# Inverting blocks of 8 as a product of three factors instead of two doubling levels, in a chunked delta-rule kernel

## The chip, the cores and the metric

The kernel runs on one core of one Trainium2 chip. The metric is the device time of one execution in microseconds (us). TensorE multiplies matrices into PSUM, VectorE, ScalarE and GpSimd work on elements, and each engine runs its own list in order; a wait holds up everything behind it on that engine.

## The reference

Two transformer layers on 4 sequences of 512 tokens, width 256. What the change touches is the attention of the first, a gated delta rule with 32 value heads of 128 by 128 state:

```python
def step(Sm, inp):
    q_, k_, v_, g_, b_ = inp
    Sm = Sm * jnp.exp(g_)[..., None, None]
    kv = jnp.einsum('bhk,bhkv->bhv', k_, Sm)
    delta = (v_ - kv) * b_[..., None]
    Sm = Sm + jnp.einsum('bhk,bhv->bhkv', k_, delta)
    o = jnp.einsum('bhk,bhkv->bhv', q_, Sm)
    return (Sm, o)
_, o = jax.lax.scan(step, S0, (qt, kt, vt, gt, bt))
```

The output is gated by silu(z), normalised and projected. A mixture of 64 experts, a second attention and a second mixture follow.

## The kernel before

The scan over tokens is done in chunks of 128. One step handles one chunk c (of 4) of one key head kh (of 16), which has two value heads, for all 4 sequences: 64 steps, written out for TensorE. Within a chunk the recurrence is a linear system with a unit lower triangular matrix of 128 by 128 per value head and sequence, so each step inverts 8 such matrices. They are inverted by doubling: blocks of 1 become blocks of 2, 4, 8, 16, 32 (levels 1 to 5, of which 1 to 4 work on the 32 by 32 diagonal blocks, four to a matrix), then 64 and 128.

A level from 1 to 4 is a round trip between engines. level_x on TensorE (line 790) multiplies the masked block M by the inverse so far, Dc; inverse_copy on ScalarE (line 1116) brings the product from PSUM; level_y on TensorE (line 799) multiplies it by the transposed inverse DTc; level on VectorE (lines 1368 and 1370) subtracts the result from Dc and transposes it for the next level. A visit of TensorE is 32 matmuls of 32 by 32. GpSimd makes the four masked blocks M (line 1540) from ATc, and first_level on VectorE (lines 1360 to 1362) the inverses of blocks of 2.

The other work of a step is laid between these visits by hand, in the function step of each engine. It belongs to two chunks at once: the projections (project, project_z), keys and products of chunk c, and the output of chunk c - 1: solve, within (line 886), outputs on VectorE (line 1400), gated on GpSimd (line 1568), out_squares on ScalarE (line 1140), row_scales on VectorE (line 1432 and a Newton iteration), normed on GpSimd, turn_out on TensorE (line 903), and project_out a step later. An expert of the mixture runs in between in four small pieces. Semaphores count each kind of event, and wait(engine, name, kh, c, n) waits for the n-th event of that step.

Of the kernel before, what the change touches and what calls it, by code (L numbers as in the profile page):

```python
# [48 lines left out]
class Chain:  # L49
# [29 lines left out]
def layernorm_and_gates(nc, A, R, adram, xnbuf, xbuf, routes):  # L79
# [7 lines left out]
    with ExitStack() as ctx:  # L87
# [277 lines left out]
        def _(pool):  # L365
# [50 lines left out]
LEVELS = 5  # L416
BLK = 32
# [3 lines left out]
             compact=4, masked=2, dd=5, inv_mm=8, xs=4, hh=1)  # L421
# [5 lines left out]
DSTEPS = 116  # L427
# [8 lines left out]
def heads_and_experts(nc, A, R, adram, xnbuf, xbuf, ybuf):  # L436
# [15 lines left out]
    with ExitStack() as ctx:  # L452
# [263 lines left out]
        def _(pe):  # L716
# [332 lines left out]
        def _(act):  # L1049
# [135 lines left out]
            def step(kh, c):  # L1185
# [1102 lines left out]
```

## Time and profile before

| | |
|---|---|
| median of 3 runs | 3049.07 us (3046.72 to 3059.27) |
| the profiled execution's own time | 3051.55 us |
| its span in the trace | 3049.7 us |
| TensorE busy | 2741.8 us, 90% |
| VectorE, ScalarE, GpSimd busy | 2378.1, 1740.2, 1246.1 us |
| mean granted share of TensorE's clock | 0.967 |

The page shows busy times for the whole span. The steps lie between about 124 and 2666 us of it; before them come the layer norm and the routing, behind them the rest of the experts and the second layer. The timelines give one row for a run of like instructions of a line: start, length from the first start to the last end, engine, line, what it writes and reads, how many, and in brackets how long the engine stood idle before it and who ended that. In matmul rows an fp32 matmul counts as two records. Neighbouring rows overlap, since matmuls are pipelined: what a row costs TensorE is the distance from its start to that of the next.

### The profile page before, as it was taken

The page shows a single profiled execution, that of the slowest core. Times are in us where ns is not written, and L with a number is a line of the kernel's source. Part 1 is how long each engine was busy: PE and PEld are TensorE (multiplying, and loading weights), DVE is VectorE, ACT ScalarE, POOL GpSimd, SP SyncE. Part 2 cuts the span into 40 slices and gives each one's busy share as a digit, 9 for nine tenths or more (in the row PEclk, how much of TensorE's full clock was granted, in tenths as well). Part 3 has the DMA queues.
Part 4 walks back from the last instruction along what each step waited for, and adds up shares of the span by engine and source line. Part 5 has one row for each costly group of instructions (what it writes and reads, how often), then busy time and mean ns, then how long its engine had stood idle before and what let it go on. Part 6 is the DMA issues. An engine that isn't in the chain of part 4 may idle for free. (4 is left out here: it accounts for less than half of the span.)

```text
span 3049.7 us, 124290 instructions
## 1 busy us (share of the span) xinstructions
PE 2741.8 (90%) x52496; PEld 2278.6 (75%) x52496; DVE 2378.1 (78%) x5135; ACT 1740.2 (57%) x5589; POOL 1246.1 (41%) x1120
## 2 busy tenths in 40 slices
PE   2588898999999999999999999999999999967888
PEld 2477777878787878788888888888888787854555
DVE  7577777787888777778787878787878787748996
ACT  1365666666666666666666666666666666631111
POOL 3477674333434333433333333343434342445620
PEclk7799999999999999999999999999999999988999
DMA  4221111111111111111111111111111111153311
GB/s 172 69 82 61 29 28 44 31 45 31 44 31 44 31 29 34 41 34 41 34 39 34 41 34 41 34 41 34 41 34 41 34 32 31 40 195 97 114 63 42
DMA packets 93112, 153.99 MB, mean 50 GB/s; under 512 B 17126, under 2 KB 60821, under 8 KB 91395
## 3 DMA queue, kind: packets, MB, share of 16 engines
q1 hardware_dynamic: 69779, 112.45, 12.3%
q0 software_dynamic: 12288, 24.19, 2.5%
q10 hardware_dynamic: 10512, 9.57, 0.9%
q8 instruction: 417, 6.83, 0.9%
q14 instruction: 116, 0.95, 0.1%
HBM read 115.18 MB, written 40.37 MB: 51 GB/s over the span
## 5 line engine op out<-in xcount | busy, mean ns | idle before, releaser
L1307 DVE SCALAR_TENSOR_TENSOR p_y<-p_xr,p_cw,p_y 128x512 f32<-128x512 f32 x768 | 657.7, 865 | 31.6 <-ACT p_y L1058 14.3
L742 PE MATMUL p_psF<-xnS,p_w_hl 128*128 128x512 f32 x1536 | 424.5, 411 | 23.6 <-PEq L601 21.1
L1116 ACT ACTIVATE p_Xs<-p_psI 128x256 f32<-128x256 f32 (+1 forms) x386 | 160.3, 415 | 485.1 <-PE p_psI L790 423.2
L1532 POOL TENSOR_TENSOR p_E<-p_E,p_sj 128x512 f32<-128x512 f32 x128 | 131.3, 1047 | 713.4 <-DVE p_sj L1334 713.3
L742 PEld LDWEIGHTS p_psF<-xnS,p_w_hl 128*128 128x128 f32 x1536 | 271.5, 190 | 75.0 <-issue 25.2
L1352 DVE TENSOR_TENSOR p_ATP<-p_psF,p_E 128x512 f32<-128x512 f32 x256 | 167.3, 687 | 178.6 <-PE p_psF L777 143.0
L1540 POOL TENSOR_TENSOR p_M<-p_ATc,p_masks 128x512 f32<-128x512 f32 x128 | 171.8, 1347 | 291.6 <-ACT p_ATc L1096 291.6
L790 PEld LDWEIGHTS p_psI<-p_Dc,p_M 32*32 32x32 f32 x16384 | 171.2, 106 | 115.9 <-issue 106.8
L757 PE MATMUL p_psF<-p_w_hl,xnS 128*128 128x256 f32 x1536 | 243.8, 302 | 8.2 <-ACT p_usb L1163 5.1
L913 PE MATMUL p_psO<-p_wout,p_ont 128*128 128x256 f32 x1056 | 244.0, 382 | 1.2 <-issue 1.2
L790 PE MATMUL p_psI<-p_Dc,p_M 32*32 32x32 f32 x16384 | 201.9, 195 | 46.4 <-DVE p_DTc L1370 29.1
L1568 POOL TENSOR_TENSOR p_OG<-p_O,p_zs 128x512 f32<-128x512 f32 x130 | 186.9, 1438 | 137.3 <-ACT p_y L1058 79.8
L799 PE MATMUL p_psI<-p_Xs,p_DTc 32*32 32x32 f32 x16384 | 207.1, 195 | 38.0 <-issue 36.8
L799 PEld LDWEIGHTS p_psI<-p_Xs,p_DTc 32*32 32x32 f32 x16384 | 172.5, 106 | 86.8 <-issue 71.7
L1574 POOL TENSOR_TENSOR p_O<-p_OG,p_sm 128x512 f32<-128x512 f32 x130 | 146.3, 1146 | 187.3 <-DVE p_sm L72 187.3
L757 PEld LDWEIGHTS p_psF<-p_w_hl,xnS 128*128 128x128 f32 x1536 | 205.0, 196 | 15.7 <-ACT p_usb L1163 6.5
L913 PEld LDWEIGHTS p_psO<-p_wout,p_ont 128*128 128x128 f32 x1056 | 194.4, 190 | 27.8 <-ACT p_y L1058 2.7
L1140 ACT ACTIVATE p_O<-p_OG 128x128 f32<-128x128 f32 x520 | 153.9, 301 | 93.6 <-POOL p_OG L1568 92.7
L1055 ACT ACTIVATE p_xr<-p_psF 128x512 f32<-128x512 f32 x256 | 153.8, 601 | 84.7 <-PE p_psF L742 65.8
L1104 ACT ACTIVATE p_vs<-p_psF,p_vsc 128x128 f32<-128x128 f32 x520 | 149.8, 386 | 54.8 <-PE p_psF L767 54.4
L1785 POOL DMA_INDIRECT p_ring<-expert_out,slot_u x128 | 136.6, 1067 | 107.5 <-DVE acc L2030 40.4
L1058 ACT ACTIVATE p_y<-p_psF,p_cw 128x512 f32<-128x512 f32 x256 | 175.9, 687 | 0.8
(341 smaller groups left out, 6467.9 us busy)
## 6 DMA issues: line engine op xcount, KB each, us to landing
p_ab<-decays SPq DMA_DIRECT2D x64, 512.0 KB, 5.4
p_w_raw<-in_w_in SPq DMA_DIRECT2D x17, 768.0 KB, 3.7
p_wgu<-in_w_gu SPq DMA_DIRECT2D x60, 176.0 KB
expert_out<-p_ye ACTq DMA_DIRECT2D x73, 128.0 KB, 2.2
expert_in<-p_zero SPq DMA_DIRECT2D x16, 512.0 KB, 10.1
p_xe<-expert_in SPq DMA_DIRECT2D x60, 128.0 KB
p_wd<-in_w_down SPq DMA_DIRECT2D x60, 88.0 KB
p_wout<-in_w_out SPq DMA_DIRECT2D x16, 256.0 KB
```

The costliest lines, as they stand in the source:

```text
L742: m = pe.matmul(b4(psF[f % 2][:, :]), w_hl[:, wp, kt, ty * P:(ty + 1) * P], xnS[:, xp, kt, :].rearrange("p (b t) -> p b t", b=B)[:, :, c * ...
L757: m = pe.matmul(psF[f % 2][:, (b % 2) * 2 * P:(b % 2 + 1) * 2 * P], xnS[:, xp, kt, b * S + c * P:b * S + (c + 1) * P], w_hl[:, wp, kt, 4 * ...
L790: m = pe.matmul(psI[c % 2][quad(q), n * BLK:(n + 1) * BLK], M[quad(q), l - 1, v, b, :], Dc[(l - 1) % 2][quad(q), v, b, :], start=True, sto ...
L799: m = pe.matmul(psI[c % 2][quad(q), 256 + n * BLK:256 + (n + 1) * BLK], DTc[(l - 1) % 2][quad(q), v, b, :], Xs[quad(q), v, b, :], start=Tr ...
L913: m = pe.matmul(psOO[:, b * D:(b + 1) * D], ont[:, v, b, :], wout[:, v, :], start=(v == 0), stop=(v == 1))
L1058: act.activation(y[:, ty, :, :], b4(psF[f % 2][:, :]), ACT.Copy, scale=cw[:, ty, TAPS - 1:TAPS]).then_inc(s["drained"], 1)
L1116: act.activation(dst, src, ACT.Copy).then_inc(s["xs" if l < 5 else "join_xs"], 1)
L1140: m = act.activation(O1[:, v, b, :], OG[:, v, b, :], ACT.Square, accum_out=so[:, v, b:b + 1])
L1307: m = dve.scalar_tensor_tensor(y[:, ty, :, :], xr[:, ty, :, tap:tap + P], cw[:, ty, tap:tap + 1], y[:, ty, :, :], ALU.mult, ALU.add)
L1352: dve.tensor_tensor(ATP[c % 2][:, v, two, :, :], psF[f % 2][:, :].rearrange("p (b u t) -> p b u t", b=2, u=2), E[:, v, two, :].unsqueeze(2 ...
L1540: pool.tensor_tensor(M[:, two, :, :, :].rearrange("p l v b t -> p l (v b) t"), heads(ATc[:, :, :, :]).unsqueeze(1).to_broadcast([P, 2, 2 * ...
L1568: pool.tensor_tensor(OG[:, v, :, :], O1[:, v, :, :], zs[c % 2][:, v, :, :], ALU.mult).then_inc(s["og"], 1)
```

## The change

Blocks of 8 are no longer built by levels 1 and 2. With N the strictly triangular part of a block of 8, its inverse is (1-N)(1+N^2)(1+N^4), as N^8 is zero. VectorE makes N (in DTc[0]), its transpose (Dc[0]) and 1-N (first). TensorE squares both (squares_of, 64 matmuls), ScalarE copies the two squares in one go (square_copy, 512 columns), TensorE makes N^4 and N^2 (1-N) (fourth_power, 64), VectorE adds the unit and 1-N in one operation of 512 columns (fourth_and_left_out), TensorE multiplies the two sums (inverse_of_8, 32), and VectorE copies and transposes (blocks_of_8). Levels 3 and 4 stay, with two masks where there were four. The orders of all engines between these change with it:

```diff
 FRONT = dict(filled=SLOTS, drained=SLOTS - 2, conv=4, hist=1, silu=2, silu_v1=1, kss=1, vsc=1, s_ready=1, scan=2, diag=2, rho=1, atp=4,
-             compact=4, masked=2, dd=5, inv_mm=8, xs=4, hh=1)
+             compact=4, masked=1, dd=5, inv_mm=7, xs=3, hh=1)
...
+            def blocks(c, half, left, right):
+
+                for n in range(2 * B):
+                    v, b = n // B, n % B
+                    for q in range(4):
+                        m = pe.matmul(psI[c % 2][quad(q), 256 * half + n * BLK:256 * half + (n + 1) * BLK], left[quad(q), v, b, :], right[quad(q), v, b, :], start=True, stop=True)
+                return m
+
+            def squares_of(kh, c):
+
+                wait(pe, "dd", kh, c, 1)
+                wait(pe, "tt", kh, c, 1, ago=2)
+                pe.nop(nofuse=True)
+                blocks(c, 0, DTc[0], Dc[0])
+                blocks(c, 1, Dc[0], DTc[0]).then_inc(s["inv_mm"], 1)
+
+            def fourth_power(kh, c):
+
+                wait(pe, "xs", kh, c, 1)
+                pe.nop(nofuse=True)
+                blocks(c, 0, N2[:, 1, :, :, :], N2[:, 0, :, :, :])
+                blocks(c, 1, N2[:, 0, :, :, :], first).then_inc(s["inv_mm"], 1)
+
+            def inverse_of_8(kh, c):
+
+                wait(pe, "dd", kh, c, 2)
+                pe.nop(nofuse=True)
+                blocks(c, 1, DTc[1], Dc[1]).then_inc(s["inv_mm"], 1)
...
                 project(kh, c, 3)
-                level_x(kh, c, 1)
+                squares_of(kh, c)
                 within(kh, c - 1, 0)
-                level_y(kh, c, 1)
+                fourth_power(kh, c)
                 within(kh, c - 1, 1)
-                project(kh, c, 2, (0, 3))
-                level_x(kh, c, 2)
-                project(kh, c, 2, (3, 6))
+                inverse_of_8(kh, c)
+                project(kh, c, 2)
                 expert(kh, c, EX_UP)
-                level_y(kh, c, 2)
+                level_x(kh, c, 3)
                 state_update(kh, c - 1)
-                if c == 0:
-                    project_z(kh, c, (2,))
-                level_x(kh, c, 3)
+                level_y(kh, c, 3)
                 expert(kh, c, EX_DOWN)
-                if c != 0:
-                    project_z(kh, c, (2,))
-                level_y(kh, c, 3)
-                project_z(kh, c, (3,))
+                project_z(kh, c, (2,))
                 level_x(kh, c, 4)
                 turn_out(kh, c - 1)
                 level_y(kh, c, 4)
+                project_z(kh, c, (3,))
...
+            def square_copy(kh, c):
+                wait(act, "inv_mm", kh, c, 1)
+                act.activation(N2[:, :, :, :, :].rearrange("p u v b t -> p (u v b t)"), psI[c % 2][:, :], ACT.Copy).then_inc(s["xs"], 1)
...
-                inverse_copy(kh, c, 1)
+                square_copy(kh, c)
                 silu_z(kh, c, 0)
                 evacuate(kh, c, 3)
                 out_squares(kh, c - 1, 0)
-                inverse_copy(kh, c, 2)
                 evacuate(kh, c, 2)
                 expert(kh, c, EX_UP)
+                inverse_copy(kh, c, 3)
                 out_squares(kh, c - 1, 1)
-                inverse_copy(kh, c, 3)
                 inverse_copy(kh, c, 4)
...
+            def fourth_and_left_out(kh, c):
+
+                wait(dve, "inv_mm", kh, c, 2)
+                wait(dve, "dd", kh, c, 1)
+                flat = lambda ap: ap.rearrange("p u v b t -> p (u v b t)")
+                dve.tensor_tensor(flat(fourth_and_left[:, :, :, :, :]), psI[c % 2][:, :], flat(unit_and_first[:, :, :, :, :]), ALU.add).then_inc(s["dd"], 1)
+
+            def blocks_of_8(kh, c):
+                wait(dve, "inv_mm", kh, c, 3)
+                link(kh, dve.tensor_copy(heads(Dc[0][:, :, :, :]), vb(psI[c % 2][:, 256:512])))
+                dve.transpose(heads(DTc[0][:, :, :, :]), heads(Dc[0][:, :, :, :])).then_inc(s["dd"], 1)
...
                 first_level(kh, c)
+                fourth_and_left_out(kh, c)
                 outputs(kh, c - 1, 0)
-                level(kh, c, 1)
                 outputs(kh, c - 1, 1)
+                blocks_of_8(kh, c)
                 conv(kh, c, 3, (0, 1))
-                level(kh, c, 2)
                 row_scales(kh, c)
                 level(kh, c, 3)
                 conv(kh, c, 3, (2,))
```

On GpSimd the two calls of mask become one, behind rho_w. The first mask of the constants now holds the strictly triangular part of blocks of 8, and a unit block is written once at the start (unit_and_first).

TensorE's list in the middle of a step, before, from the projection of VALUES1 to the state update (L790 is level_x, L799 level_y, L886 within, L742 project, L930 the expert, L896 state_update; xN counts matmuls):

```order
L742 MATMUL p_psF<-xnS,p_w_hl 128x512 x6
L790 MATMUL p_psI<-p_Dc,p_M 32x32 x32
L886 MATMUL p_psO<-p_Ws,p_ATP 128x128 x4
L799 MATMUL p_psI<-p_Xs,p_DTc 32x32 x32
L886 MATMUL p_psO<-p_Ws,p_ATP 128x128 x4
L742 MATMUL p_psF<-xnS,p_w_hl 128x512 x3
L790 MATMUL p_psI<-p_Dc,p_M 32x32 x32
L742 MATMUL p_psF<-xnS,p_w_hl 128x512 x3
L930 MATMUL p_psF<-p_xeT,p_wgu 88x128 x2
L799 MATMUL p_psI<-p_Xs,p_DTc 32x32 x32
L896 MATMUL p_psS<-p_Wr,p_ktok 128x128 x8
```

The same place in the changed kernel (L793 is blocks, L921 within, L750 project, L965 the expert, L825 level_x, L931 state_update):

```order
L750 MATMUL p_psF<-xnS,p_w_hl 128x512 x6
L793 MATMUL p_psI<-p_Dc,p_DTc 32x32 x32
L793 MATMUL p_psI<-p_DTc,p_Dc 32x32 x32
L921 MATMUL p_psO<-p_Ws,p_ATP 128x128 x4
L793 MATMUL p_psI<-p_Xs 32x32 x32
L793 MATMUL p_psI<-p_unit_and_first,p_Xs 32x32 x32
L921 MATMUL p_psO<-p_Ws,p_ATP 128x128 x4
L793 MATMUL p_psI<-p_fourth_and_left 32x32 x32
L750 MATMUL p_psF<-xnS,p_w_hl 128x512 x6
L965 MATMUL p_psF<-p_xeT,p_wgu 88x128 x2
L825 MATMUL p_psI<-p_Dc,p_M 32x32 x32
L931 MATMUL p_psS<-p_Wr,p_ktok 128x128 x8
```

Four visits of 32 matmuls stood ahead of the state update; now there are two of 64, one of 32 that follows within directly, and the first visit of level 3.

The end of the step, before, from the state update to the next step's projections (L933 is the expert's last product, L757 project_z, L903 turn_out):

```order
L896 MATMUL p_psS<-p_Wr,p_ktok 128x128 x8
L790 MATMUL p_psI<-p_Dc,p_M 32x32 x32
L933 MATMUL p_psF<-p_wd,p_hb 128x256
L757 MATMUL p_psF<-p_w_hl,xnS 128x256 x6
L799 MATMUL p_psI<-p_Xs,p_DTc 32x32 x32
L757 MATMUL p_psF<-p_w_hl,xnS 128x256 x6
L790 MATMUL p_psI<-p_Dc,p_M 32x32 x32
L903 MATMUL p_psO<-ident,p_O 128x128 x8
L799 MATMUL p_psI<-p_Xs,p_DTc 32x32 x32
L742 MATMUL p_psF<-xnS,p_w_hl 128x512 x12
```

And in the changed kernel (L834 is level_y, L968 the expert, L765 project_z, L938 turn_out):

```order
L931 MATMUL p_psS<-p_Wr,p_ktok 128x128 x8
L834 MATMUL p_psI<-p_Xs,p_DTc 32x32 x32
L968 MATMUL p_psF<-p_wd,p_hb 128x256
L765 MATMUL p_psF<-p_w_hl,xnS 128x256 x6
L825 MATMUL p_psI<-p_fourth_and_left,p_M 32x32 x32
L938 MATMUL p_psO<-ident,p_O 128x128 x8
L834 MATMUL p_psI<-p_Xs,p_fourth_and_left 32x32 x32
L765 MATMUL p_psF<-p_w_hl,xnS 128x256 x6
L750 MATMUL p_psF<-xnS,p_w_hl 128x512 x12
```

The first visit of level 3 has gone from this place, the second now precedes the expert's last product, and the second piece of project_z has moved from ahead of level 4 to behind it.

VectorE's list between the same places, before (L1400 is outputs, L1368 and L1370 level, L1307 conv, L1429 and L1432 the start of row_scales):

```order
L1362 STREAM_TRANSPOSE p_Dc<-p_DTc 128x256
L1400 TENSOR_TENSOR p_O<-p_psO,p_O 128x512
L1368 TENSOR_TENSOR p_Dc<-p_Dc,p_psI 128x256
L1370 STREAM_TRANSPOSE p_DTc<-p_Dc 128x256
L1400 TENSOR_TENSOR p_O<-p_psO,p_O 128x512
L1307 SCALAR_TENSOR_TENSOR p_y<-p_xr,p_cw,p_y 128x512 x2
L1368 TENSOR_TENSOR p_Dc<-p_Dc,p_psI 128x256
L1370 STREAM_TRANSPOSE p_DTc<-p_Dc 128x256
L1429 TENSOR_SCALAR p_xq<-p_ss 128x4
L1432 TENSOR_TENSOR p_sm<-p_so,p_xq 128x8
```

And in the changed kernel (L1403 is fourth_and_left_out, L1446 outputs, L1407 and L1408 blocks_of_8, L1340 conv, L1475 and L1478 row_scales):

```order
L1395 STREAM_TRANSPOSE p_Dc<-p_DTc 128x256
L1396 TENSOR_TENSOR p_unit_and_first<-p_identc,p_DTc 128x256
L1403 TENSOR_TENSOR p_fourth_and_left<-p_psI,p_unit_and_first 128x512
L1446 TENSOR_TENSOR p_O<-p_psO,p_O 128x512 x2
L1407 COPY p_Dc<-p_psI 128x256
L1408 STREAM_TRANSPOSE p_DTc<-p_Dc 128x256
L1340 SCALAR_TENSOR_TENSOR p_y<-p_xr,p_cw,p_y 128x512 x2
L1475 TENSOR_SCALAR p_xq<-p_ss 128x4
L1478 TENSOR_TENSOR p_sm<-p_so,p_xq 128x8
```

Where outputs of the first value head followed first_level, fourth_and_left_out now stands between them; both outputs come together, and the copy and transpose of blocks_of_8 behind them.

## Rows read from the trace of the kernel before

**Rows 1.** The page, busy time of each engine and number of its instructions, TensorE first.

```profile
PE 2741.8 (90%) x52496; PEld 2278.6 (75%) x52496; DVE 2378.1 (78%) x5135; ACT 1740.2 (57%) x5589; POOL 1246.1 (41%) x1120
```

**Rows 2.** TensorE's timeline, 1500 to 1545 us: start us, us, engine, line, tiles, count.

```profile
1507.58 0.75 PE L790 MATMUL p_psI<-p_Dc,p_M 32*32 32x32 f32 x64
1508.26 1.16 PE L886 MATMUL p_psO<-p_Ws,p_ATP 128*128 128x128 f32 x8
1509.35 0.75 PE L799 MATMUL p_psI<-p_Xs,p_DTc 32*32 32x32 f32 x64
1510.03 1.16 PE L886 MATMUL p_psO<-p_Ws,p_ATP 128*128 128x128 f32 x8
1510.95 0.94 PE L742 MATMUL p_psF<-xnS,p_w_hl 128*128 128x512 f32 x3
1511.82 0.99 PE L790 MATMUL p_psI<-p_Dc,p_M 32*32 32x32 f32 x64
1512.74 0.96 PE L742 MATMUL p_psF<-xnS,p_w_hl 128*128 128x512 f32 x3
1513.55 0.60 PE L930 MATMUL p_psF<-p_xeT,p_wgu 128*88 128x128 f32 x4
...
1519.45 0.97 PE L757 MATMUL p_psF<-p_w_hl,xnS 128*128 128x256 f32 x6
1520.62 0.79 PE L790 MATMUL p_psI<-p_Dc,p_M 32*32 32x32 f32 x64 [0.19 <-DVE p_DTc L1370]
1521.34 1.09 PE L903 MATMUL p_psO<-ident,p_O 128*128 128x128 f32 x8
1522.36 0.75 PE L799 MATMUL p_psI<-p_Xs,p_DTc 32*32 32x32 f32 x64
1523.05 0.73 PE L742 MATMUL p_psF<-xnS,p_w_hl 128*128 128x512 f32 x2
1524.43 2.56 PE L742 MATMUL p_psF<-xnS,p_w_hl 128*128 128x512 f32 x10 [0.65 <-issue]
```

**Rows 3.** The page, groups of instructions: busy, mean ns, idle before them, releaser.

```profile
L790 PE MATMUL p_psI<-p_Dc,p_M 32*32 32x32 f32 x16384 | 201.9, 195 | 46.4 <-DVE p_DTc L1370 29.1
...
L799 PE MATMUL p_psI<-p_Xs,p_DTc 32*32 32x32 f32 x16384 | 207.1, 195 | 38.0 <-issue 36.8
```

**Rows 4.** VectorE's timeline of the same stretch.

```profile
1509.46 0.69 DVE L1400 TENSOR_TENSOR p_O<-p_psO,p_O 128x512 f32<-128x512 f32 x1 [2.61 <-PE p_psO L886]
...
1516.27 0.36 DVE L1432 TENSOR_TENSOR p_sm<-p_so,p_xq 128x8 f32<-128x8 f32 x1
...
1519.57 0.42 DVE L1368 TENSOR_TENSOR p_Dc<-p_Dc,p_psI 128x256 f32<-128x256 f32 x1 [0.28 <-PE p_psI L799]
1520.02 0.45 DVE L1370 STREAM_TRANSPOSE p_DTc<-p_Dc 128x256 f32<-128x256 f32 x1
```

**Rows 5.** ScalarE's timeline of the same stretch.

```profile
1512.95 0.36 ACT L1116 ACTIVATE p_Xs<-p_psI 128x256 f32<-128x256 f32 x1
1513.74 0.60 ACT L1055 ACTIVATE p_xr<-p_psF 128x512 f32<-128x512 f32 x1 [0.44 <-PE p_psF L742]
...
1514.96 0.31 ACT L1140 ACTIVATE p_O<-p_OG 128x128 f32<-128x128 f32 x1
...
1516.04 0.19 ACT L1140 ACTIVATION_READ_ACCUMULATOR p_O<-p_OG 128x1 f32 x1
```

**Rows 6.** GpSimd's timeline of the same stretch.

```profile
1510.39 1.28 POOL L1568 TENSOR_TENSOR p_OG<-p_O,p_zs 128x512 f32<-128x512 f32 x1
```

**Rows 7.** The page, DMA queue of instructions: packets, MB, share.

```profile
q8 instruction: 417, 6.83, 0.9%
```

**Rows 8.** TensorE's timeline, 1118 to 1131 us.

```profile
1117.84 0.32 PE L799 MATMUL p_psI<-p_Xs,p_DTc 32*32 32x32 f32 x13 [1.30 <-issue]
...
1122.53 0.46 PE L799 MATMUL p_psI<-p_Xs,p_DTc 32*32 32x32 f32 x33 [0.20 <-issue]
...
1127.37 0.84 PE L799 MATMUL p_psI<-p_Xs,p_DTc 32*32 32x32 f32 x43 [1.56 <-issue]
```

More of the change, by code:

```diff
@@ L416 @@
 LEVELS = 5
+FIRST_LEVEL = 3
 BLK = 32
@@ L426 @@
 PER_DMA = dict(ab_in=16, ex_in=48, y_out=16)
-DSTEPS = 116
+DSTEPS = 108
 STEPS = HK * NC
@@ L483, in heads_and_experts @@
         ATc = sb("ATc", [P, 2, B, BLK])
-        M = sb("M", [P, LEVELS - 1, 2, B, BLK])
-        Dc = [sb(f"Dc{k}", [P, 2, B, BLK]) for k in range(2)]
-        DTc = [sb(f"DTc{k}", [P, 2, B, BLK]) for k in range(2)]
+        M = sb("M", [P, 2, 2, B, BLK])
+        unit_and_first = sb("unit_and_first", [P, 2, 2, B, BLK])
+        fourth_and_left = sb("fourth_and_left", [P, 2, 2, B, BLK])
+        first = unit_and_first[:, 1, :, :, :]
+        Dc = [sb("Dc0", [P, 2, B, BLK])[:, :, :, :], fourth_and_left[:, 0, :, :, :]]
+        DTc = [sb("DTc0", [P, 2, B, BLK])[:, :, :, :], fourth_and_left[:, 1, :, :, :]]
         Xs = sb("Xs", [P, 2, B, BLK])
         Xs6 = sb("Xs6", [P, 2, B, 2 * BLK])
+        N2 = Xs6[:, :, :, :].rearrange("p v b t -> p (v b t)").rearrange("p (u v b t) -> p u v b t", u=2, v=2, b=B)
         D64 = sb("D64", [P, 2, B, 2 * BLK])
@@ L778, in products @@
                 m.then_inc(s["filled"], 1)
+            def blocks(c, half, left, right):
[19 more added lines that the diff above has]
+                blocks(c, 1, DTc[1], Dc[1]).then_inc(s["inv_mm"], 1)
             def level_x(kh, c, l):
                 wait(pe, "dd", kh, c, l)
-                wait(pe, "masked", kh, c, 1 if l < 3 else 2)
-                if l == 1:
-                    wait(pe, "tt", kh, c, 1, ago=2)
+                wait(pe, "masked", kh, c, 1)
                 pe.nop(nofuse=True)
@@ L789, in level_x @@
                     for q in range(4):
-                        m = pe.matmul(psI[c % 2][quad(q), n * BLK:(n + 1) * BLK], M[quad(q), l - 1, v, b, :], Dc[(l - 1) % 2][quad(q), v, b, :], start=True, stop=True)
+                        m = pe.matmul(psI[c % 2][quad(q), n * BLK:(n + 1) * BLK], M[quad(q), l - FIRST_LEVEL, v, b, :], Dc[(l - 1) % 2][quad(q), v, b, :], start=True, stop=True)
                 m.then_inc(s["inv_mm"], 1)
             def level_y(kh, c, l):
-                wait(pe, "xs", kh, c, l)
+                wait(pe, "xs", kh, c, l - 1)
                 pe.nop(nofuse=True)
@@ L1092, in compact @@
                 wait(act, "atp", kh, c, 4)
-                wait(act, "masked", kh, c, 2, ago=1)
+                wait(act, "masked", kh, c, 1, ago=1)
                 wait(act, "dd", kh, c, 1, ago=1)
@@ L1108, in inverse_copy @@
                 if l < 5:
-                    wait(act, "inv_mm", kh, c, 2 * (l - 1) + 1)
+                    wait(act, "inv_mm", kh, c, 2 * (l - FIRST_LEVEL) + 4)
                 else:
@@ L1532, in scaled_decays, with mask @@
                     pool.tensor_tensor(E[:, v, :, :], E[:, v, :, :], over(sj[:, :, v]), ALU.mult).then_inc(s["diag"], 1)
-            def mask(kh, c, half):
-                if half == 0:
-                    wait(pool, "compact", kh, c, 4)
-                    wait(pool, "inv_mm", kh, c, 8, ago=1)
-                two = slice(2 * half, 2 * half + 2)
-                pool.tensor_tensor(M[:, two, :, :, :].rearrange("p l v b t -> p l (v b) t"), heads(ATc[:, :, :, :]).unsqueeze(1).to_broadcast([P, 2, 2 * B, BLK]),
-                                   masks[:, 1 + 2 * half:3 + 2 * half, :].unsqueeze(2).to_broadcast([P, 2, 2 * B, BLK]), ALU.mult).then_inc(s["masked"], 1)
+            def mask(kh, c):
+                wait(pool, "compact", kh, c, 4)
+                wait(pool, "inv_mm", kh, c, 7, ago=1)
+                pool.tensor_tensor(M[:, :, :, :, :].rearrange("p l v b t -> p l (v b) t"), heads(ATc[:, :, :, :]).unsqueeze(1).to_broadcast([P, 2, 2 * B, BLK]),
+                                   masks[:, FIRST_LEVEL:, :].unsqueeze(2).to_broadcast([P, 2, 2 * B, BLK]), ALU.mult).then_inc(s["masked"], 1)
             def rho_w(kh, c):
@@ L1600, in step @@
                     scatter(kh, c, range(0, 4))
-                mask(kh, c, 0)
                 rho_w(kh, c - 1)
-                mask(kh, c, 1)
+                mask(kh, c)
                 gated(kh, c - 1, 0)
```

12 lines of the change are left out of this document (8 added, 4 removed).

## Prediction

> **What bounds the kernel now.** I read the page first: TensorE is busy for 2741.8 of 3049.7 us, VectorE for 78%, the others for less [rows 1]. A busy share says little by itself, so the next view was TensorE's timeline of one step, one of the 64 (16 head pairs by 4 chunks). In the stretch around the change the reader is to see that almost every row starts where the one before ends [rows 2]: TensorE walks through its list and stands still in few places. The groups of instructions name two kinds of those places [rows 3]: visits of the block inversion that wait for the transposed block from VectorE (29.1 us, line 1370), and "issue", where nothing that the profile shows is waited for (36.8 us on line 799). So a step lasts as long as TensorE's list plus its stalls, and whatever makes TensorE wait longer is paid 64 times.
>
> I call the visits of the inversion X1, Y1, ... X4, Y4 (level_x on line 790, level_y on line 799), and the new ones S (squares_of), F (fourth_power), I (inverse_of_8). All times below are counted from the start of X1, at 1507.58 in [rows 2]. S takes its place.
>
> **TensorE's own work.** A visit of 32 matmuls is 64 instructions, as each is recorded twice; 0.68 us lie between its start and the next row's (X1 to within 0). Its row is 0.75 long, a single instruction of it 0.195 [rows 3], so the following 63 start some 9 ns apart, and 64 more in the same visit cost 0.56. S and F have 64 matmuls: 1.24 each (1.36 if each half cost a full visit). I costs 0.68. Added: 3.16. Removed: X1, Y1, X2, Y2 at 0.68, 0.68, 0.92, 0.69 (the last by the others), 2.97. The projection of VALUES0 is no longer cut; its pieces, 0.87 and 0.81, become one, which I count as no gain. within 1 now stands between two visits and costs 1.09, as within 0 does, in place of 0.92. If nothing else waited, TensorE's step would grow by 3.16 - 2.97 + 0.17, about 0.4 us, 0.6 if X2 is put at 0.68 (it had a stall inside). By count there are 288 small matmuls a step where there were 256.
>
> **What moves on VectorE, and who waits for it.** VectorE runs in order. Before, outputs(0) followed first_level directly and ran at 1.88 (1509.46), as soon as within 0 was done [rows 4]. Now fourth_and_left_out stands ahead of it and waits for F. Worked out: S 0 to 1.24, within 0 to 2.33, F to 3.57 (its result 0.07 later, as 0.75 is to 0.68); the square copy of ScalarE (512 wide, bounded by the 0.36 of the 256 wide row and the 0.60 of line 1055 [rows 5]) hides behind within 0. fourth_and_left_out reads 512 from PSUM like outputs, 0.69: 3.70 to 4.39. So outputs(0) ends near 5.0, where it ended at 2.57. Everything behind it in the output chain follows:
> GpSimd's gated(0) began 0.24 after outputs(0) ended and takes 1.28 [rows 6]: now 5.25 to 6.53; gated(1) to 7.9. (A mask of GpSimd falls away, but it ended before gated(0), and gated now waits for VectorE: no gain.)
> ScalarE: out_squares(0) to 7.8. Then come, as the new order has it, evacuate(2) and the small expert copy, 1513.74 to 1514.96, 1.22 [rows 5]: 9.05. Then inverse_copy(3), 0.36: 9.4 (X3's matmuls are done by 8.3: F 3.57, within 1.09, I 0.68, the projection 1.68, the expert 0.6, X3 0.68). Then out_squares(1), from 1514.96 to 0.19 after 1516.04, 1.27: 10.65. Before it was done at 8.65.
> row_scales needs both squares. It began at 8.69, right behind them [rows 4]; now at 10.7. Then VectorE does row_scales and level(3) in order: from 1516.27 to 1520.47, 4.2, less 0.28 for which level(3) stood waiting for Y3, gives 3.92: 14.6. X4 starts 0.15 after that transpose (1520.62 against 1520.47): 14.75, where it started at 13.04.
> TensorE gets to X4 earlier than that. Its list up to X4 was 12.85 (13.04 less the 0.19 that X4 waited). Take off 2.97 for four visits, and 0.98 for project_z(3) (1519.45 to where X4 began to wait, 1520.43), which moves behind Y4; add 3.16 and 0.17: 12.2. The stall ahead of X4 grows from 0.19 to 2.5 us, and project_z(3), which covered part of it, now stands where nothing is waited for. X4 (0.72), turn_out (1.02), Y4 (0.69) and project_z(3) (0.98) end at 18.15, where the next step began at 15.47: +2.7. Off this I take 0.6: the "issue" gaps at the end of the step, 0.65 in this one (1524.43; the 36.8 us of line 799 over 64 steps are 0.58), should close while X4 waits. Left: **+2.1 us a step**.
> Queued behind level(3) on VectorE are the last tap of conv 3, the new state, conv 2 and level(4). Their next user on TensorE, the first visit of level 5, comes only behind project_z(3), two projections and project_out of the next step, so I add nothing for them. GpSimd's two operations of normed, about as long as gated's 1.28, start with the end of row_scales, 0.9 before X4 starts; turn_out may wait some tenths for the second, which I leave out.
>
> **The supply of instructions.** The "issue" gaps lie at equal distances. In [rows 8] they stand at 1117.84, 1122.53 and 1127.37, in the middle of visits. From each to the next I count exactly 126 matmuls in the rows left out, with as many weight loads: 252 instructions. The instruction queue brought 417 packets of 6.83 MB in all [rows 7], 16.4 KB each, and the 104,992 loads and matmuls of TensorE [rows 1] over 417 are 252 too. So TensorE gets its program in packets of that many, and when it uses one up too fast it stands until the next is there: 4.69 us passed with 0.20 of standing, 4.84 with 1.56. The visits use up the program fastest. The least time of one block I bound from below by the gap in X2 of [rows 2] (0.99 long, where 0.75 is usual: counting 126 back from somewhere inside X2 leads to between X1's middle and Y1's start, 3.1 to 4.3 us earlier; I take 3.4), and from above by 4.84.
> S, within 0, F and within 1 hold 272 matmul records in 4.66 us, 2.2 blocks. Some 2.2 block ends fall in it. The block behind the first I take to be there, as the stretch before (solve, a projection) uses few instructions; behind the other 1.2 it is not. A block there is used up in 2.2 us (118 records of visits at 9 ns and a within of 1.09), so each stands 1.2 (3.4 - 2.2) to 2.6 (4.84 - 2.2): 1.4 to 3.1 a step, all of it ahead of outputs. I take **+1.5**, near the lower end, where the gap of the step read lies. What stands in I and the projection behind it costs nothing while X4 waits.
> The Trainium skill, Runtime: NRT & Kernel Launch, section Instruction fetch mechanics, says that TensorE's instruction buffer is refilled in blocks of 256 instructions and that crossing a block is mostly hidden. The trace agrees on the block (252 loads and matmuls, the rest semaphores) and not on the hiding: 1.56 us stood open. By the page this term is nothing and the sum is the first rival's.
>
> **Sum.** (2.1 + 1.5) x 64 = 230 us. The profiled execution's own time is 3051.55 (span 3049.7); the median of three is 3049.07, 2.5 lower. 3051.55 + 230 - 2.5 is about **3280 us**, 7.6% slower. The first steps, which also scatter tokens, are counted like the others.
>
> **Rivals.**
> 1. The supply stays hidden. For it: X1, within 0 and Y1 rarely show a gap today. Then 2.1 x 64 = 134: 3184. Against it: X1 uses up half a block, S a whole one in 1.24 us. Chance 0.20.
> 2. Every block in the dense stretch takes 4.84: 2.1 + 3.1 = 5.2 a step, 333 us: 3382. For it: two neighbours at 4.69 and 4.84. Chance 0.13.
> 3. The output chain is not what holds X4, because VectorE or ScalarE catches up somewhere that I count in full. Then only TensorE's work is left, 0.4 to 0.6 a step: 3075 to 3087. Against it: row_scales started 0.04 behind the squares in the step read. Chance 0.07.
> 4. Faster: the inversion has one round trip between engines less, its chain no longer ends last, and the waits for line 1370 (29.1 us) and the gaps of line 799 (36.8) go: 66 less 0.4 x 64 = 26 of work, 40 us won, 3009. It decides if level(3)'s transpose is done before TensorE gets to X4 at 12.2; by my chain it is at 14.6. Chance 0.05.
> My forecast, 3220 to 3345 around 3280, has 0.55. The range that leaves out 2 in 10 reaches from just below rival 1 to part of the way to rival 2: 3165 to 3360. A measurement of this kernel tells about 0.5% from no change (15 us). Faster by more: 0.05 (rival 4). Within: 0.03, the low end of rival 3 with a little less work. Slower: 0.92.
>
> **What the profile of the changed kernel would show.** S and F rows of 128 records, 1.3 us long where no gap falls in them; outputs(0) at about 4.4 after S starts, not 1.9; the longest total among TensorE's waits is X4 for level(3)'s transpose, over 100 us; "issue" gaps move from Y3, Y4 into S, F and I and grow; project_z(3) follows Y4 without a gap. The forecast is wrong if out_squares(1) is done as early as before, if X4 starts without a wait, or if S and F show no gaps. A step then costs 0.4 to 0.6 us more in the first two cases and 2.1 in the third, not 3.6.

## Result and the profile of the changed kernel

The changed kernel took 3304.27 us (median of 8 runs, 3299.32 to 3307.81), the kernel before 3053.4 on the same chip (8 runs, 3046.06 to 3059.27): 1.0824 times as long, with a 95% interval of 1.0809 to 1.0838. That is 250.9 us, 3.9 for each of the 64 steps. The profiled execution has a span of 3301.4 us and a mean granted clock of 0.938, against 0.967 before.

The page of the changed kernel, busy time of each engine, and the instruction queue, as in [rows 1, 7]:

```profile
PE 2839.2 (86%) x56592; PEld 2382.0 (72%) x56592; DVE 2273.0 (69%) x5072; ACT 1735.8 (53%) x5525; POOL 1158.6 (35%) x1056
...
q8 instruction: 449, 7.36, 0.9%
```

TensorE has 97 us more work and 252 us more span: about 60% of the loss is standing still, and part of the work is the lower clock (below). No other engine has become busier. What TensorE waits for in the changed kernel (us in total, times, longest):

```profile
PE p_psI L825 <- DVE p_fourth_and_left L1416: 133.7, 64, 3.5
PE p_psI L793 <- issue: 105.6, 95, 2.3
...
PE p_psI L834 <- ACT p_Xs L1146: 15.0, 16, 1.8
...
PE p_psI L834 <- issue: 9.1, 19, 0.7
PE p_psO L921 <- issue: 8.4, 6, 2.0
```

The first is X4 waiting for the transpose of level(3), in every step. The second are gaps inside S, F and I. Both kinds were small before: 29.1 us for line 1370, 36.8 for the gaps of line 799 [rows 3]. One step on TensorE, from S on (S and F are L793, I the last L793, X3 and X4 L825, Y3 and Y4 L834):

```profile
1669.95 0.72 PE L793 MATMUL p_psI<-p_Dc,p_DTc 32*32 32x32 f32 x62
...
1671.16 1.16 PE L921 MATMUL p_psO<-p_Ws,p_ATP 128*128 128x128 f32 x8
1672.25 0.72 PE L793 MATMUL p_psI<-p_Xs 32*32 32x32 f32 x62
...
1673.97 0.44 PE L793 MATMUL p_psI<-p_unit_and_first,p_Xs 32*32 32x32 f32 x28 [0.66 <-issue]
1674.34 1.16 PE L921 MATMUL p_psO<-p_Ws,p_ATP 128*128 128x128 f32 x8
1675.43 0.75 PE L793 MATMUL p_psI<-p_fourth_and_left 32*32 32x32 f32 x64
...
1678.13 0.33 PE L825 MATMUL p_psI<-p_Dc,p_M 32*32 32x32 f32 x16
1678.82 0.61 PE L825 MATMUL p_psI<-p_Dc,p_M 32*32 32x32 f32 x48 [0.36 <-issue]
...
1682.62 1.07 PE L765 MATMUL p_psF<-p_w_hl,xnS 128*128 128x256 f32 x6
1686.52 1.08 PE L825 MATMUL p_psI<-p_fourth_and_left,p_M 32*32 32x32 f32 x64 [2.83 <-DVE p_fourth_and_left L1416]
1687.53 1.97 PE L938 MATMUL p_psO<-ident,p_O 128*128 128x128 f32 x8
1689.42 0.94 PE L834 MATMUL p_psI<-p_Xs,p_fourth_and_left 32*32 32x32 f32 x64
```

Against [rows 2] three things show. S takes 1.21 us (to within 0), as costed; F takes 2.09, with a gap. From F's gap to the one in X3 lie 126 matmul records (28 of F, 8, 64, 6 and 4 of the projection and the expert, 16 of X3): one block of instructions, 4.85 us long. And X4 stands 2.83 us, after which X4 and turn_out take 1.01 and 1.89 us, where they took 0.72 and 1.02.

VectorE in the same step:

```profile
1674.47 0.69 DVE L1403 TENSOR_TENSOR p_fourth_and_left<-p_psI,p_unit_and_first 128x512 f32<-128x512 f32 x1 [5.86 <-PE p_psI L793]
1675.07 1.28 DVE L1446 TENSOR_TENSOR p_O<-p_psO,p_O 128x512 f32<-128x512 f32 x2
...
1681.34 0.17 DVE L1478 TENSOR_TENSOR p_sm<-p_so,p_xq 128x8 f32<-128x8 f32 x1 [0.90 <-ACT p_O L1174]
1681.55 1.55 DVE L66 TENSOR_SCALAR p_sm<-p_sm 128x12 int32<-128x12 int32 x1
...
1685.47 0.42 DVE L1414 TENSOR_TENSOR p_fourth_and_left<-p_Dc,p_psI 128x256 f32<-128x256 f32 x1
1685.93 0.45 DVE L1416 STREAM_TRANSPOSE p_fourth_and_left<-p_fourth_and_left 128x256 f32<-128x256 f32 x1
```

row_scales starts 11.39 us after S, right behind ScalarE's squares; level(3) follows it without a pause and X4 waits for its transpose. (In this step row_scales is about 1.2 us longer than on average, by the 1.55 of line 66, and starts 1.05 earlier.) ScalarE there:

```profile
1677.38 0.31 ACT L1174 ACTIVATE p_O<-p_OG 128x128 f32<-128x128 f32 x1 [3.95 <-POOL p_OG L1612]
...
1678.57 0.57 ACT L1085 ACTIVATE p_xr<-p_psF 128x512 f32<-128x512 f32 x1
...
1679.77 0.37 ACT L1146 ACTIVATE p_Xs<-p_psI 128x256 f32<-128x256 f32 x1
1680.04 0.30 ACT L1174 ACTIVATE p_O<-p_OG 128x128 f32<-128x128 f32 x1
```

evacuate(2) (L1085) and inverse_copy(3) (L1146) run ahead of out_squares(1) (L1174), whose input, GpSimd's second gated, has been done since 1678.96. In this step ScalarE goes without idle time from out_squares(0), which waited for the first gated, to out_squares(1); in most steps it does not (below).

### The profile page after: what moved, and what is told of

It reads as the page before. It is cut to its first block and busy times, and to the rows that moved or that the text cites. A ratio compares the mean times of both kernels' runs of the same rounds, so it can differ in the third digit from the quotient of the medians.

```text
span 3301.4 us, 132108 instructions
## 1 busy us (share of the span) xinstructions
PE 2839.2 (86%) x56592; PEld 2382.0 (72%) x56592; DVE 2273.0 (69%) x5072; ACT 1735.8 (53%) x5525; POOL 1158.6 (35%) x1056
## 5 line engine op out<-in xcount | busy, mean ns | idle before, releaser
L1340 DVE SCALAR_TENSOR_TENSOR p_y<-p_xr,p_cw,p_y 128x512 f32<-128x512 f32 x768 | 627.8, 826 | 86.4 <-ACT p_y L1088 69.9
L750 PE MATMUL p_psF<-xnS,p_w_hl 128*128 128x512 f32 x1536 | 417.5, 415 | 21.5 <-PEq L607 21.3
L750 PEld LDWEIGHTS p_psF<-xnS,p_w_hl 128*128 128x128 f32 x1536 | 290.1, 199 | 78.9 <-issue 22.6
L1146 ACT ACTIVATE p_Xs<-p_psI 128x256 f32<-128x256 f32 (+1 forms) x258 | 112.3, 435 | 414.6 <-PE p_psI L825 321.6
L1403 DVE TENSOR_TENSOR p_fourth_and_left<-p_psI,p_unit_and_first 128x512 f32<-128x512 f32 x64 | 44.3, 692 | 407.0 <-PE p_psI L793 407.0
L1174 ACT ACTIVATE p_O<-p_OG 128x128 f32<-128x128 f32 x520 | 154.0, 303 | 271.6 <-POOL p_OG L1612 270.6
L765 PE MATMUL p_psF<-p_w_hl,xnS 128*128 128x256 f32 x1536 | 258.5, 315 | 0.3 <-issue 0.3
L1618 POOL TENSOR_TENSOR p_O<-p_OG,p_sm 128x512 f32<-128x512 f32 x130 | 161.1, 1260 | 202.2 <-DVE p_sm L72 202.2
L765 PEld LDWEIGHTS p_psF<-p_w_hl,xnS 128*128 128x128 f32 x1536 | 218.3, 207 | 7.3 <-issue 0.5
L1595 POOL TENSOR_TENSOR p_Wr<-p_Ws,p_rho 128x512 f32<-128x512 f32 x96 | 97.8, 1040 | 351.5 <-ACT p_Ws L1168 351.5
L1085 ACT ACTIVATE p_xr<-p_psF 128x512 f32<-128x512 f32 x256 | 153.3, 599 | 95.7 <-PE p_psF L750 94.2
L825 PE MATMUL p_psI<-p_fourth_and_left,p_M 32*32 32x32 f32 x4096 | 55.9, 207 | 133.8 <-DVE p_fourth_and_left L1416 133.7
L921 PE MATMUL p_psO<-p_Ws,p_ATP 128*128 128x128 f32 x1040 | 155.7, 294 | 8.4 <-issue 8.4
L825 PEld LDWEIGHTS p_psI<-p_fourth_and_left,p_M 32*32 32x32 f32 x4096 | 49.6, 119 | 145.9 <-issue 145.6
```

What stands on the lines that cost most here:

```text
L750: m = pe.matmul(b4(psF[f % 2][:, :]), w_hl[:, wp, kt, ty * P:(ty + 1) * P], xnS[:, xp, kt, :].rearrange("p (b t) -> p b t", b=B)[:, :, c * ...
L765: m = pe.matmul(psF[f % 2][:, (b % 2) * 2 * P:(b % 2 + 1) * 2 * P], xnS[:, xp, kt, b * S + c * P:b * S + (c + 1) * P], w_hl[:, wp, kt, 4 * ...
L921: m = pe.matmul(psO[v][:, b * P:(b + 1) * P], ATP[c % 2][:, v, b, 1, :], Ws[:, v, b, :], start=True, stop=True)
L1085: act.activation(xr[:, ty, :, TAPS - 1:], b4(psF[f % 2][:, :]), ACT.Copy)
L1174: m = act.activation(O1[:, v, b, :], OG[:, v, b, :], ACT.Square, accum_out=so[:, v, b:b + 1])
L1340: m = dve.scalar_tensor_tensor(y[:, ty, :, :], xr[:, ty, :, tap:tap + P], cw[:, ty, tap:tap + 1], y[:, ty, :, :], ALU.mult, ALU.add)
```

## The experiments

No kernel below leaves anything out. Times are given as the ratio to the kernel before on the same chip, since chips differ by up to 0.5%; the changed kernel's is 1.0824. One point of it, 1%, is 30.5 us.

### The chain to X4: four orders

**ScalarE: the second squares ahead of evacuate(2).**

```diff
                 out_squares(kh, c - 1, 0)
+                out_squares(kh, c - 1, 1)
                 evacuate(kh, c, 2)
                 expert(kh, c, EX_UP)
                 inverse_copy(kh, c, 3)
-                out_squares(kh, c - 1, 1)
```

> The changed kernel with one line moved on ScalarE: the squares of the second value head (out_squares(1)) directly behind those of the first, ahead of evacuate(2), the expert copy and inverse_copy(3). Theory 1 (the output chain holds row_scales, row_scales holds level(3) on VectorE, and that holds X4): the squares are done about 1.7 us earlier after the start of S, X4 starts 1.6 us earlier, its wait of 133.7 us in total falls below 50, and the kernel takes about 3200 us. Theory 2 (only the supply of instructions and the added matmuls cost): no change, 3304. Theory 3 (the inversion itself is late, X4 waits for Y3): no change, or slower, since inverse_copy(3) comes 1.3 us later.

Measured 1.0571 (1.0552 to 1.0591), 77 us less than the changed kernel. Its waits:

```profile
PE p_psI L793 <- issue: 111.2, 95, 2.6
PE p_psI L825 <- DVE p_fourth_and_left L1416: 57.8, 49, 3.3
```

The wait of X4 lost 76 us; the gaps stayed. That the time fell by as much is in part chance. X4 starts only 0.66 us a step earlier, where 1.6 were expected, and 0.59 more comes behind it, 0.30 of this in turn_out, as the clock rose (mean granted 0.952); Y3's wait for ScalarE's copy, which now comes later, grew from 15.0 to 36.8 us. Averaged over the steps the second squares end 10.65 us after S starts instead of 12.39, but row_scales starts only at 11.39: VectorE's two taps of conv 3 are next in its list and last longer. They stand behind blocks_of_8, which waited for I on TensorE in 42 steps (47.0 us). row_scales waited for the squares 84.3 us, in every step, in the changed kernel, and 10.2 us here.

**VectorE: outputs(0) ahead of fourth_and_left_out again.**

```diff
-                fourth_and_left_out(kh, c)
                 outputs(kh, c - 1, 0)
+                fourth_and_left_out(kh, c)
                 outputs(kh, c - 1, 1)
```

> The changed kernel with one line moved on VectorE: outputs(0) ahead of fourth_and_left_out, as it stood ahead of level 1 before. If the wait for F ahead of outputs(0) were the whole cause of the late output chain, X4 would start 1.6 us earlier and the kernel take about 3200. By my schedule ScalarE's order keeps out_squares(1) behind inverse_copy(3), which waits for X3, so that only some 0.5 us of the 1.6 come back: about 3270. If VectorE's order doesn't matter: 3304.

Measured 1.0773 (1.0744 to 1.0803): 16 us, less than expected. outputs(0) starts 2.51 us after S instead of 5.50, and still the second squares end at 12.37 instead of 12.39. What ScalarE's evacuations wait for on TensorE's projections, in the changed kernel and in this run:

```profile
ACT p_xr L1085 <- PE p_psF L750: 94.2, 108, 2.7
```

```profile
ACT p_xr L1085 <- PE p_psF L750: 272.9, 129, 5.8
```

Of these, evacuate(2) has 34.4 us in 43 steps and 215.6 us in all 64. So with outputs early ScalarE only stands longer ahead of evacuate(2), which waits for the projection of VALUES0. The link that I held for the first one of the chain does not bind alone.

**Both together.**

> Both edits at once: on VectorE outputs(0) ahead of fourth_and_left_out, on ScalarE out_squares(1) ahead of evacuate(2). The first alone gave 16 us, the second 79 against the changed kernel. With the squares early, VectorE's conv taps are what holds row_scales (11.4 after the start of S, where the squares are done at 10.65), and outputs(1) still waits for within(1) behind F; so outputs(0) early brings little more: 3215 to 3240, X4's wait about 50 us in total. If the two delays were independent parts of one chain they would add up to more, 3190 or below.

Measured 1.0478 (1.0439 to 1.0518), 106 us less. With the squares early, the move of outputs is worth 28 us more: row_scales starts at 10.90 instead of 11.39, and X4's wait falls to 47.0 us. The expectation, that outputs would bring little more, missed.

**VectorE: level(3) ahead of row_scales.**

```diff
-                row_scales(kh, c)
                 level(kh, c, 3)
+                row_scales(kh, c)
```

> The changed kernel with level(3) ahead of row_scales on VectorE. X4 then waits only for Y3, so its wait goes (133.7 us to under 30). If that wait is the cost as such, the kernel gains 100 us or more: 3170 to 3200. By the output chain row_scales begins 1.4 us later, normed follows, and turn_out waits some 2.9 us for it instead: a step gets about 0.9 us longer, 3360. So the wait moves from X4 to turn_out.

Measured 1.1273 (1.1243 to 1.1303), 137 us more. X4 starts at 14.71 instead of 16.46, and the wait has moved behind it:

```profile
PE p_psO L938 <- POOL p_O L1618: 203.7, 130, 2.9
```

turn_out now waits for normed, which needs row_scales. TensorE needs both row_scales and level(3), and VectorE does one after the other: row_scales now begins at 14.33, 1.6 us after the squares are done. So it is not level(3) alone. The loss is more than twice the 56 us that were expected; TensorE's busy time rose by 79 us (2839.2 to 2918.6), at a mean granted clock of 0.913.

### The supply of instructions: the same time with 8 and with 128 instructions

Two kernels are the kernel before with work repeated (the same products into the same place, so nothing else changes). In one, X1's 32 matmuls are issued twice, 128 instructions and 0.56 us more; in the other, within 0 issues two of its four matmuls twice, 8 instructions and half of its 1.09 us, 0.54.

```diff
                         m = pe.matmul(psI[c % 2][quad(q), n * BLK:(n + 1) * BLK], M[quad(q), l - 1, v, b, :], Dc[(l - 1) % 2][quad(q), v, b, :], start=True, stop=True)
+                if l == 1:
+                    for n in range(2 * B):
...
-                for b in range(B):
+                for b in (0, 1, *range(B)) if v == 0 else range(B):
```

> The kernel before, with the 32 matmuls of X1 issued twice (the same product into the same place, so the result is the same): 0.56 us of TensorE and 128 instructions more a step, in the dense stretch. Theory of the supply: 36 us of work and 25 to 60 us of issue gaps on top: 1.02 to 1.03 of the kernel before. If instructions as such cost nothing: the same as the run with two matmuls of within(0) repeated, about 1.01.

> The kernel before, with two of the four matmuls of within(0) issued twice (the same product into the same place): 0.54 us of TensorE more a step at nearly the same point, but 8 instructions instead of 128. Theory of the supply: the work alone, at most 35 us, 1.00 to 1.012 of the kernel before, and no more issue gaps than before (some 77 us over all lines). If the cost of the doubled X1 is just that TensorE and the output chain come later, both runs take the same.

Measured 1.031 (1.0267 to 1.0353) and 1.01 (1.0063 to 1.0137): 3148.44 and 3084.12 us. The waits with X1 twice (L804 is level_y in it):

```profile
PE p_psI L804 <- issue: 84.4, 101, 1.9
...
PE p_psI L790 <- issue: 18.2, 33, 1.4
```

And with within 0 longer:

```profile
PE p_psI L799 <- issue: 48.2, 59, 2.1
...
PE p_psI L790 <- issue: 13.4, 22, 1.2
```

By the starts of the rows X1 took 0.54 us more in the one and within 0 took 0.44 more in the other, which makes 6 us over 64 steps. The runs are 64 us apart, and 41 us of that stands in these rows as gaps, 53 in all rows with "issue". So most of the difference goes with the number of instructions and not with the time of the matmuls.

**In the changed kernel, a stretch of few instructions ahead of F.**

```diff
                 within(kh, c - 1, 0)
+                project(kh, c, 2)
                 fourth_power(kh, c)
                 within(kh, c - 1, 1)
                 inverse_of_8(kh, c)
-                project(kh, c, 2)
```

> The changed kernel with the projection of VALUES0 (six wide matmuls, 1.5 us, 12 instructions) moved from behind I to between within(0) and F. Theory of the supply: F and I are then fed while the projection runs, and the issue gaps on the line of the new visits, 105.6 us in 95 gaps, fall below half; F ends about where it ended, since the projection takes the place of the gap, and the step is the same or up to 0.4 us longer, as X4 still waits for row_scales: 3295 to 3330. If the gaps come from something else in these visits (operands, the second half of a bank), they stay at about 100 us and the kernel gets 1 us a step slower, 3370.

Measured 1.088 (1.0847 to 1.0913), as expected:

```profile
PE p_psI L825 <- DVE p_fourth_and_left L1416: 103.2, 56, 3.2
PE p_psI L793 <- issue: 44.6, 45, 1.9
PE p_psI L825 <- DVE p_DTc L1408: 35.8, 62, 1.1
```

The gaps of S, F and I fell by 61 us, so they do hang on how densely the instructions follow; those of the other visits grew by 23. The time did not fall. F comes 1.7 us later and outputs(0) 0.7, so that the second squares end at 12.52 although evacuate(2) no longer waits for the projection in any step. X3, which has only the expert ahead of it now, waits for blocks_of_8 instead, and TensorE's busy time rose by 50 us (2839.2 to 2888.9), at a mean granted clock of 0.920.

### The end of the step

**project_z(3) between X4 and turn_out.**

```diff
                 level_x(kh, c, 4)
+                project_z(kh, c, (3,))
                 turn_out(kh, c - 1)
                 level_y(kh, c, 4)
-                project_z(kh, c, (3,))
```

> The changed kernel with project_z(3) between X4 and turn_out on TensorE, instead of behind Y4. It is to tell why turn_out takes 1.70 us a step in the changed kernel and 1.20 before. If it stands because its second half waits for GpSimd's second normed (which ends about 0.75 us after X4's visit), project_z(3), 0.82 us long, covers that wait: turn_out back to about 1.02 to 1.2, 0.35 to 0.5 us a step, 22 to 32 us, near 3275. If it is the lower clock that TensorE is granted behind the wait for level 4, the work at that clock only changes its order: project_z(3) then runs at 1.65 in these steps, turn_out stays near 1.9 there, and the time stays at 3295 to 3305.

Measured 1.0748 (1.0721 to 1.0775), 23 us less, as a wait of turn_out for the second normed would have it: turn_out takes 1.30 us on average instead of 1.68. One matmul of it, shortest, median and longest in ns, in the changed kernel:

```profile
L938 PE MATMUL p_psO<-ident,p_O x520: 272/421/477, 155.5 to 2945.4; 128*128 128x128 f32 x174
```

and with project_z(3) ahead of it:

```profile
L938 PE MATMUL p_psO<-ident,p_O x520: 271/273/422, 156.1 to 2923.4; 128*128 128x128 f32 x174
```

So the clock came back as well (mean granted 0.941 to 0.948 in the four runs, against 0.935 to 0.940). The idle time of line 938 for normed fell from 19.4 to 6.9 us; how much of the 23 us is the wait and how much the clock is not told apart by this run.

**project_z(3) ahead of X4, as before.**

```diff
+                project_z(kh, c, (3,))
                 level_x(kh, c, 4)
                 turn_out(kh, c - 1)
                 level_y(kh, c, 4)
-                project_z(kh, c, (3,))
```

> The changed kernel with project_z(3) ahead of X4 again, as in the kernel before. The prediction's term: 0.98 us a step of work moves into the wait for level 4, 63 us; the wait for line 1416 falls from 133.7 us to about 70 to 80, and the kernel to about 3240. If the lower clock behind that wait is caused by the idle time, a shorter wait also gives back some of turn_out's 0.5 us a step: granted clock up from 0.938 to 0.945 or more, 3215 to 3235. If the end of the step is bound by VectorE's or ScalarE's list and not by TensorE, nothing comes of it: 3295 to 3305.

Measured 1.0655 (1.0631 to 1.0679), 52 us less, where some 64 were expected. Its waits:

```profile
PE p_psI L825 <- DVE p_fourth_and_left L1416: 81.1, 62, 2.5
PE p_psI L834 <- issue: 30.1, 33, 1.9
```

X4's wait lost 53 us, as the term of 0.98 a step says (63). The clock rose to 0.954, but the expected gain by it did not show; the gaps of level_y grew by 21 us. The end of the step is denser again, which may be why; this was not tried by itself.

### Versions

**The three moves at once** (squares, outputs, project_z(3) ahead of X4).

> The changed kernel with three moves at once: out_squares(1) ahead of evacuate(2), outputs(0) ahead of fourth_and_left_out, and project_z(3) ahead of X4. With the first two the time was 3205 and the wait for level 4 47 us over 40 steps; project_z(3) covers most of what is left of it: 35 to 60 us less, 3145 to 3170, with the wait for line 1416 under 15 us and the gaps of the visits (issue) still above 100 us. If instead the gaps grow by what the wait loses, since the same instructions follow more densely, 3180 to 3205.

Measured 1.0367 (1.0334 to 1.04), 34 us below the two moves, just short of the expected band. X4's wait is 20.6 us, where under 15 were expected; the gaps of S, F and I are 114.0 and of level_y 23.1.

**Everything laid anew.** TensorE: S, both within, F, the projection, I, expert, state update, X3, project_z(2), Y3, expert, project_z(3), X4, turn_out, Y4. VectorE: both outputs, fourth_and_left_out, one tap of conv 3, blocks_of_8, row_scales, level(3), two taps. ScalarE: both squares ahead of evacuate(2).

> The product of three factors in another order, built on what the runs showed. TensorE: S, within(0), within(1), F, the projection of VALUES0, I, expert, state update, X3, project_z(2), Y3, expert, project_z(3), X4, turn_out, Y4, so that thin work lies between the dense visits and both outputs no longer wait for F. VectorE: both outputs ahead of fourth_and_left_out, one tap of conv 3 behind it, the other two behind level(3). ScalarE: both squares ahead of evacuate(2). By the two theories together X4's wait falls below 40 us, the issue gaps of the new visits below 40, and the step ends about where that of the kernel before ends, with fewer gaps: 0.98 to 1.01 of the kernel before. If the added 32 matmuls and the longer visits cost by themselves more than 0.6 us a step, it stays above 1.02.

Measured 1.0252 (1.0216 to 1.0287), the best of all versions, but slower than before: the expectation missed.

```profile
PE p_psI L793 <- issue: 58.0, 81, 2.3
PE p_psI L834 <- issue: 46.2, 44, 1.9
...
PE p_psI L825 <- issue: 17.4, 28, 1.1
PE p_psI L825 <- DVE p_DTc L1408: 8.8, 14, 1.1
PE p_psI L825 <- DVE p_fourth_and_left L1416: 2.5, 13, 0.2
```

X4's wait is gone: 175 us of the 251 were order, with the clock that went with it (mean granted 0.964; the same matmuls keep TensorE busy for 2774.2 us, 65 less than in the changed kernel). What is left, 77 us, is about as large as what the gaps have grown by: 121.6 us in the three rows with "issue", against 47.8 before (36.8 in [rows 3] and 11.0 on line 790). That is not the whole account, as TensorE's busy time is 32 us above the kernel before and its waits for other engines are some 17 us shorter. The kernel before with X1 twice, which has as many matmul records (56592), takes 1.031. No order that I found beats the kernel before.

## Why the prediction came out, and where it did not

Averages here are over the starts of the rows named, from step 9 on, in the timelines of the two kernels; they move by up to 0.04 with the steps taken.

**The sum.** From X1 to X4 13.32 us passed before, from S to X4 16.48 now: +3.16, where the prediction had 14.75 and 1.5 against 13.04, +3.21. From X4 to the next step's S, 25.94 and 26.91: +0.97, where it had 0.98 less 0.6, +0.38. The late steps make 4.1, all 64 of the timed runs 3.9, the forecast was 3.6. The size of the front part was right, but not the way to it: the delay came along two branches, of which the sum had one, and with larger gaps. That they gave 3.2 all the same is in part luck. The back part was mis-sized.

**The visits.** S takes 1.22 us in the median and F 1.22 at the least, I 0.67: costed at 1.24 and 0.68.

**The step that failed: "Everything behind it in the output chain follows", and with it "What stands in I and the projection behind it costs nothing while X4 waits."** outputs(0) did move, to 5.50 after S (4.39, or 5.9 with the gaps). But undoing that alone moved the squares by 0.02. A second branch is as long. On ScalarE out_squares(1) stands behind evacuate(2), and that waits for the projection of VALUES0, which stands on TensorE behind S, F and I with all their gaps. One step of this kind, on TensorE (the end of I and the projection) and on ScalarE (the end of out_squares(0), and evacuate(2)):

```profile
1246.97 0.31 PE L793 MATMUL p_psI<-p_fourth_and_left 32*32 32x32 f32 x12 [1.55 <-issue]
1247.21 1.65 PE L750 MATMUL p_psF<-xnS,p_w_hl 128*128 128x512 f32 x6
```

```profile
1247.77 0.19 ACT L1174 ACTIVATION_READ_ACCUMULATOR p_O<-p_OG 128x1 f32 x1
1248.90 0.60 ACT L1085 ACTIVATE p_xr<-p_psF 128x512 f32<-128x512 f32 x1 [0.94 <-PE p_psF L750]
```

In 43 of the 64 steps ScalarE stands ahead of evacuate(2) like this; in the other 21, as in the step shown first, it goes from out_squares(0) to out_squares(1) without a pause, and the chain by outputs holds. inverse_copy(3) waited for X3 in 3 steps. By the prediction's list the projection is done at about 7.1 (3.57, 1.09, 0.68 and 1.68, and 0.07 for its result), 0.7 before out_squares(0) at 7.8, so the shorter branch fell out of the sum. Measured, the projection starts at 7.54 instead of 5.34 and evacuate(2) at 9.62. From there 1.25 to inverse_copy(3), 0.27 to out_squares(1) and its 1.27 make 12.4, where the squares end (12.39). The chain from the squares on was right: row_scales at 12.44 (12.2 with the gaps) and level(3) done at 16.31 (16.1). The run that moved the squares gave 77 us, the one that moved outputs 16; with the squares out of the way outputs was worth 28.

**The supply.** The gaps of line 793 lie in F (59 of 64 steps) and in I (34), hardly in S (2), though S was named. X3 starts at 9.70, where the prediction's list gives 7.62 (3.57, 1.09, 0.68, 1.68 and 0.6): they cost 2.1 us a step ahead of it, of which 1.8 are idle time in the rows, not 1.5. By that list the branch by the projection had 0.7 of slack, so about 1.4 of it reached the squares. Between neighbouring gaps in the visits of the changed kernel there always lies a multiple of nearly the same number of matmul records: in all 120 pairs 125.25 to 128 to a block, some 252 instructions with the loads, and in 49 of them just one block. The last 126 ahead of a gap took 3.48 us in the median, near the 3.4 that I took. The Trainium skill, Runtime: NRT & Kernel Launch, section Instruction fetch mechanics, has the refill in blocks of 256 and its crossing mostly hidden. The runs agree on the block; in visits of small matmuls 105.6 us stand open, and most of the 64 us between 128 instructions more and 8 are gaps.

**The back part, the term that was mis-sized.** The credit of 0.6 came as 0.31: X4 0.08, Y4 0.08 and the projection behind 0.15. The gaps there did close (L834 from 36.8 to 9.1), yet the rows run at the lower clock in part of the steps. turn_out, left out at "some tenths", costs 0.50 more (1.18 to 1.68). Part of it is normed: in the steps at full clock it takes 1.37, where the median before was 1.02. The rest is the clock, which has no term in the prediction: 1.90 in the steps at half of it. The run with project_z(3) ahead of turn_out brought 0.38 a step of it back. project_z(3) itself cost 1.01, forecast 0.98. The first visit of level 5 came out 0.15 shorter, which nothing in the prediction had.

**The rivals.** "The supply stays hidden" falls by the two runs on instructions. "The output chain is not what holds X4" falls by X4's wait in all 64 steps and by the run that moved the squares. "Faster" asked for level(3)'s transpose by 12.2; it came at 16.31. "Every block takes 4.84" is too much: 3.48 in the median of those ahead of a gap.

**What stays open.** The share of the clock in the loss: the 65 us of busy time that the last version saves with the same matmuls bear on it, but granted clock and waits mostly move together in these runs. That VectorE's taps are the next bound once the squares are early was read from start times, not tried by itself.

## What to carry to other kernels

Fewer round trips do not help where the new ones are denser: count the instructions of a dense stretch, not only the time of its matmuls, against the supply that the gaps already show. Before moving a chain, work out every branch into the operation that joins them (here the squares, by ScalarE's place in line behind a copy that waits for TensorE), and keep one that is within a microsecond of the longest. A wait that an edit opens on TensorE needs work laid into it; work that covered one is not moved away unless it covers another.

## What the runs showed of the hardware

The price of a wait does not end with it. The granted clock of TensorE around the X4 of the step shown (start and end, us, busy time and count of PE, PEld, DVE, ACT, POOL, granted clock, DMA share, GB/s):

```profile
1684.00:1686.00 2.00, 0.00 (x0) 0.00 (x0) 1.73 (x10) 0.00 (x0) 0.56 (x1) 0.99 0.00 0
1686.00:1688.00 2.00, 1.48 (x66) 1.45 (x67) 2.00 (x4) 0.35 (x2) 1.92 (x2) 0.50 0.04 12
1688.00:1690.00 2.00, 2.00 (x54) 1.58 (x53) 1.93 (x4) 1.38 (x4) 0.00 (x0) 0.65 0.20 69
1690.00:1692.00 2.00, 2.00 (x30) 1.81 (x28) 1.87 (x7) 1.34 (x4) 0.92 (x1) 1.00 0.00 1
```

The engine stood 2.83 us, and the clock was at the lower of its two levels, 1.2 GHz instead of 2.4, when work came back. Not every wait does this: after the 1.50 us ahead of the X4 at 1818.37 it stayed at 1.00. From step 9 on, turn_out ran below the full clock, all through or in part, in 38 of 56 steps. The Trainium skill, TensorE: Matmul & The Clock Gate, Part 1, describes a gate with a half and a full rate set by how busy the engine has been; the two levels here agree with it.
